# Routed experts two pairs at a time, with the down products two places behind and gathers twelve pairs ahead

### What does this kernel compute?

```python
logits = x @ router_w.T                       # 4096 tokens, E = 64 experts
topk_w, topk_ids = top_k(softmax(logits), 8)  # normalised to sum 1
pos = position of each (token, k) within its expert;  valid = pos < 64
xb = x_buf.reshape(64, 64, 128)               # 64 slots of each expert, gathered rows
g = einsum('ecd,edf->ecf', xb, w_gate)        # f = 96
u = einsum('ecd,edf->ecf', xb, w_up)
h = silu(g) * u
y = einsum('ecf,efd->ecd', h, w_down)
routed = segment_sum(y[safe] * (flat_w * valid), tok)
out = routed + (silu(x @ ws_gate) * (x @ ws_up)) @ ws_down
```

### What does the change do?

Two pairs become one step of the loops of all engines, 16 steps in place of 32. A step's gate and up products fill one PSUM bank (4 x 128 columns), so that one copy, one silu and one VectorE product serve two pairs; the weighing stays one instruction for each expert, and the scatter one for each pair. `hexp` gets three buffers. TensorE does the transposes of step i, the up products of step i - 1 and the down products of step i - 3, which is two steps behind the up products. GpSimd starts 12 gathers before the first scatter in place of 8; its loop and its 32 gathers and 32 scatters are otherwise the same.

```diff
--- before.py
+++ after.py
@@ -33,7 +33,7 @@
 E0, K0N, F0, CAP = 64, 8, 96, 64
 EP = E0 // 2
 EP_EARLY = 12
-AHEAD = 8
+AHEAD = 12
 ROW = D + E0
 NKEY = T * K0N
 NEG = -3.0e38
@@ -1373,9 +1373,9 @@
         wd_e = sb("wd_early", [F0, 2 * EP_EARLY, D], where=AB)
         wsgu_sb = sb("wsgu_sb", [P, 2 * F0], where=AB)
         wsd_sb = sb("wsd_sb", [F0, D], where=AB)
-        xgT = [sb(f"xgT{b}", [P, P], where=AB) for b in range(2)]
-        sil = [sb(f"sil{b}", [F0, P], where=AB) for b in range(2)]
-        hexp = [sb(f"hexp{b}", [F0, P], where=AB) for b in range(2)]
+        xgT = [sb(f"xgT{b}", [P, 2 * P], where=AB) for b in range(2)]
+        sil = [sb(f"sil{b}", [F0, 2, P], where=AB) for b in range(2)]
+        hexp = [sb(f"hexp{b}", [F0, 2, P], where=AB) for b in range(3)]
         A = scope()
         SA = StageA(sb, sem, A)
         A.close()
@@ -1414,40 +1414,64 @@
             k = 2 * (pair - EP_EARLY)
             return wgu_l[:, k:k + 2], wd_l[:, k:k + 2]
 
-        def expert_silu(act, m):
-            act.wait_ge(s_["gu_mm"], m + 1)
-            if m >= 2:
-                act.wait_ge(s_["hexp_sb"], m - 1)
-            nc.scalar.activation(sil[m % 2][:, :], bank[2 + m % 2][0:F0, 0:P], ACT.Silu).then_inc(s_["sil_sb"], 1)
-
-        def expert_weigh(dve, m):
-
-            dve.wait_ge(s_["y_mm"], m + 1)
-            for h in range(2):
-                part = slice(h * CAP, (h + 1) * CAP)
-                w = rows_all[part, m * ROW + D + 2 * m + h:m * ROW + D + 2 * m + h + 1]
-                ins = nc.vector.tensor_scalar(y_all[part, m * D:(m + 1) * D], bank[4 + m % 2][part, 0:D], w, None, ALU.mult)
-            ins.then_inc(s_["y_sb"], 1)
-
-        def expert_up(pe, m):
-            wgu, _ = late_early(m)
-            pe.wait_ge(s_["xgT_sb"], m + 1)
-            if m >= 2:
-                pe.wait_ge(s_["hexp_sb"], m - 1)
-            for gu in range(2):
+        def gate_up(i):
+            return bank[2 + i % 2][0:F0, :].rearrange("f (p g c) -> f p g c", p=2, g=2)
+
+        def two_copy(act, i):
+            act.wait_ge(s_["xgT_mm"], i + 1)
+            nc.scalar.copy(xgT[i % 2][:, :], bank[i % 2][:, 0:2 * P]).then_inc(s_["xgT_sb"], 1)
+
+        def two_silu(act, i):
+            act.wait_ge(s_["gu_mm"], i + 1)
+            if i >= 2:
+                act.wait_ge(s_["hexp_sb"], i - 1)
+            nc.scalar.activation(sil[i % 2][:, :, :], gate_up(i)[:, :, 0, :], ACT.Silu).then_inc(s_["sil_sb"], 1)
+
+        def two_product(dve, i):
+            dve.wait_ge(s_["sil_sb"], i + 1)
+            if i >= 3:
+                dve.wait_ge(s_["y_mm"], i - 2)
+            nc.vector.tensor_tensor(hexp[i % 3][:, :, :], sil[i % 2][:, :, :], gate_up(i)[:, :, 1, :], ALU.mult).then_inc(s_["hexp_sb"], 1)
+
+        def two_weigh(dve, i):
+            dve.wait_ge(s_["y_mm"], i + 1)
+            for p in range(2):
+                m = 2 * i + p
                 for h in range(2):
-                    ins = nc.tensor.matmul(bank[2 + m % 2][0:F0, gu * P + h * CAP:gu * P + (h + 1) * CAP], wgu[:, h, gu, :],
-                                           xgT[m % 2][:, h * CAP:(h + 1) * CAP], start=True, stop=True)
+                    part = slice(h * CAP, (h + 1) * CAP)
+                    w = rows_all[part, m * ROW + D + 2 * m + h:m * ROW + D + 2 * m + h + 1]
+                    ins = nc.vector.tensor_scalar(y_all[part, m * D:(m + 1) * D], bank[4 + i % 2][part, p * D:(p + 1) * D], w, None, ALU.mult)
+                ins.then_inc(s_["y_sb"], 1)
+
+        def two_transpose(pe, i):
+            for p in range(2):
+                m = 2 * i + p
+                pe.wait_ge(gathered[m % 8], 16 * (m // 8 + 1))
+                ins = nc.tensor.transpose(bank[i % 2][:, p * P:(p + 1) * P], rows_all[:, m * ROW:m * ROW + D], ident[:, :])
+            ins.then_inc(s_["xgT_mm"], 1)
+
+        def two_up(pe, i):
+            pe.wait_ge(s_["xgT_sb"], i + 1)
+            if i >= 2:
+                pe.wait_ge(s_["hexp_sb"], i - 1)
+            for p in range(2):
+                wgu, _ = late_early(2 * i + p)
+                for gu in range(2):
+                    for h in range(2):
+                        at = p * 2 * P + gu * P + h * CAP
+                        ins = nc.tensor.matmul(bank[2 + i % 2][0:F0, at:at + CAP], wgu[:, h, gu, :],
+                                               xgT[i % 2][:, p * P + h * CAP:p * P + (h + 1) * CAP], start=True, stop=True)
             ins.then_inc(s_["gu_mm"], 1)
 
-        def expert_down(pe, m):
-            _, wd = late_early(m)
-            pe.wait_ge(s_["hexp_sb"], m + 1)
-            if m >= 2:
-                pe.wait_ge(s_["y_sb"], m - 1)
-            for h in range(2):
-                ins = nc.tensor.matmul(bank[4 + m % 2][h * CAP:(h + 1) * CAP, 0:D], hexp[m % 2][:, h * CAP:(h + 1) * CAP], wd[:, h, :],
-                                       start=True, stop=True)
+        def two_down(pe, i):
+            pe.wait_ge(s_["hexp_sb"], i + 1)
+            if i >= 2:
+                pe.wait_ge(s_["y_sb"], 2 * (i - 1))
+            for p in range(2):
+                _, wd = late_early(2 * i + p)
+                for h in range(2):
+                    ins = nc.tensor.matmul(bank[4 + i % 2][h * CAP:(h + 1) * CAP, p * D:(p + 1) * D], hexp[i % 3][:, p, h * CAP:(h + 1) * CAP],
+                                           wd[:, h, :], start=True, stop=True)
             ins.then_inc(s_["y_mm"], 1)
 
         C.pair = pair
@@ -1611,12 +1635,11 @@
             shared_down(B, 1)
 
 
-            for m in range(EP):
-                act.wait_ge(s_["xgT_mm"], m + 1)
-                a.copy(xgT[m % 2][:, :], bank[m % 2][:, 0:P]).then_inc(s_["xgT_sb"], 1)
-                if m >= 1:
-                    expert_silu(act, m - 1)
-            expert_silu(act, EP - 1)
+            for i in range(EP // 2 + 1):
+                if i < EP // 2:
+                    two_copy(act, i)
+                if i >= 1:
+                    two_silu(act, i - 1)
             C.act(act)
 
 
@@ -1654,14 +1677,11 @@
             dve.wait_ge(s_["slot_index"], 1)
             v.tensor_scalar(tok_row[:, :], dest_row[:, :], 3, None, ALU.logical_shift_right).then_inc(s_["slot_index"], 1)
 
-            for m in range(EP):
-                dve.wait_ge(s_["sil_sb"], m + 1)
-                if m >= 2:
-                    dve.wait_ge(s_["y_mm"], m - 1)
-                v.tensor_tensor(hexp[m % 2][:, :], sil[m % 2][:, :], bank[2 + m % 2][0:F0, P:2 * P], ALU.mult).then_inc(s_["hexp_sb"], 1)
-                if m >= 1:
-                    expert_weigh(dve, m - 1)
-            expert_weigh(dve, EP - 1)
+            for i in range(EP // 2 + 2):
+                if i < EP // 2:
+                    two_product(dve, i)
+                if i >= 2:
+                    two_weigh(dve, i - 2)
             C.dve(dve)
 
 
@@ -1698,16 +1718,15 @@
             pe.wait_ge(s_["ysh_sb"], B)
             t.transpose(bank[6][0:CAP, 0:E0], slot_key[:, :], ident[0:E0, 0:E0]).then_inc(s_["slotT_mm"], 1)
             pe.wait_ge(s_["early_weights"], 16 * 3)
-            for m in range(EP + 2):
-                if m == EP_EARLY:
-                    pe.wait_ge(s_["late_weights"], 16 * 12)
-                if m < EP:
-                    pe.wait_ge(gathered[m % 8], 16 * (m // 8 + 1))
-                    t.transpose(bank[m % 2][:, 0:P], rows_all[:, m * ROW:m * ROW + D], ident[:, :]).then_inc(s_["xgT_mm"], 1)
-                if 1 <= m <= EP:
-                    expert_up(pe, m - 1)
-                if m >= 2:
-                    expert_down(pe, m - 2)
+            for i in range(EP // 2 + 3):
+                if i < EP // 2:
+                    two_transpose(pe, i)
+                if 1 <= i <= EP // 2:
+                    if 2 * (i - 1) == EP_EARLY:
+                        pe.wait_ge(s_["late_weights"], 16 * 12)
+                    two_up(pe, i - 1)
+                if i >= 3:
+                    two_down(pe, i - 3)
             C.pe(pe)
 
 
```

### What did one profiled run look like?

How to read it: one execution, slowest core, us unless ns; L and a number is a source line. 1 busy time by engine, 2 the same in 40 slices (tenths; PEclk the granted TensorE clock), 3 DMA queues, 4 the chain that set the end, 5 groups by cost and what they waited for, 6 DMA issues and landing times.

```text
span 711.9 us, 10292 instructions
## 1 busy us (share of the span) xinstructions
PE 598.6 (84%) x3267; PEld 469.1 (66%) x3267; DVE 437.0 (61%) x1448; ACT 279.8 (39%) x561; POOL 418.2 (59%) x395
## 2 busy tenths in 40 slices
PE   5999998387399982669999999989999899999773
PEld 4888897234378772447777767767777687777552
DVE  2456787699444437245576677657666776676652
ACT  3465664234022212524345245253362453542330
POOL 6354444549677773742855875766658757444370
PEclk9999999579555556687999999999999999999996
DMA  3797485497122214400300300303003000000000
GB/s 115 179 303 289 174 323 189 177 205 146 38 63 65 65 57 167 160 38 0 119 0 2 133 1 25 109 1 119 14 0 133 1 0 17 1 15 2 0 16 15
DMA packets 46949, 61.89 MB, mean 87 GB/s; under 512 B 12883, under 2 KB 39604, under 8 KB 45876
## 3 DMA queue, kind: packets, MB, share of 16 engines
q1 hardware_dynamic: 44340, 56.08, 24.7%
q0 software_dynamic: 2560, 5.23, 2.6%
HBM read 35.10 MB, written 24.13 MB: 83 GB/s over the span
## 4 chain that ended last, share of the span: by engine, by line
PE 45%; DVE 22%; ACT 8%; issue 8%; POOL 7%; DMA 3%; SPq 0%; DVEq 0%; POOLq 0%; ACTq 0%
PE pair L1203 5%; PE pair L1439 5%; PE pair L1205 4%; PE pair L1204 4%; DVE c_g L1071 4%; POOL c_acc L853 3%; DVE cand L1638 3%; DVE keyT L1640 2%; PE pair L1449 2%; PE pair L1312 2%; ACT c_sg L935 2%; PE pair L1299 2%; PE pair L1304 2%; PE pair L1706 1%; PE pair L467 1%
## 5 line engine op out<-in xcount | busy, mean ns | idle before, releaser
L853 POOL TENSOR_TENSOR c_acc<-c_acc,c_g 128x1024 f32<-128x1024 f32 x56 | 133.5, 2385 | 74.4 <-DVE c_g L1071 73.7
L935 ACT ACTIVATE c_sg<-pair 128x512 f32<-128x512 f32 x128 | 76.1, 595 | 153.2 <-PE pair L1205 152.3
L1071 DVE SCALAR_TENSOR_TENSOR c_g<-pair,c_comb,c_sg 128x256 f32<-128x256 f32 x224 | 97.0, 477 | 57.4 <-ACT c_sg L935 55.3
L1203 PE MATMUL pair<-c_w_hi,c_x3h 128*128 128x512 f32 x256 | 111.1, 434 | 9.6 <-DVE c_g L1071 7.5
L1204 PE MATMUL pair<-c_w_lo,c_x3h 128*128 128x512 f32 x256 | 101.9, 398 | 0.0
L1205 PE MATMUL pair<-c_w_hi,c_x3l 128*128 128x512 f32 x256 | 101.8, 398 | 0.0
L1203 PEld LDWEIGHTS pair<-c_w_hi,c_x3h 128*128 128x128 f32 x256 | 49.0, 192 | 29.1 <-DVE c_g L1071 19.9
L1205 PEld LDWEIGHTS pair<-c_w_hi,c_x3l 128*128 128x128 f32 x256 | 48.8, 190 | 11.6
L1204 PEld LDWEIGHTS pair<-c_w_lo,c_x3h 128*128 128x128 f32 x256 | 49.2, 192 | 7.4
L1523 POOL DMA_INDIRECT rows_all<-token_rows,tok_row x32 | 31.2, 976 | 13.2 <-issue 8.2
L1528 POOL DMA_INDIRECT routed_rows<-x1T_all,dest_row x32 | 32.3, 1011 | 10.2 <-issue 9.0
(11 more groups left out here) (336 smaller groups left out, 1518.0 us busy)
## 6 DMA issues: line engine op xcount, KB each, us to landing
routed_rows<-rows_all SPq DMA_DIRECT2D x8, 2048.0 KB
c_c<-routed_rows SPq DMA_DIRECT2D x7, 2048.0 KB, 7.9
token_rows<-a_xw SPq DMA_DIRECT2D x8, 384.0 KB, 3.3
a_x<-in_L_attn_x SPq DMA_DIRECT2D x8, 256.0 KB, 3.2
base_all<-a_xw SPq DMA_DIRECT2D x8, 256.0 KB, 3.8
c_c<-routed_rows SPq DMA_DIRECT2D x4, 512.0 KB, 5.3
out<-c_outb SPq DMA_DIRECT2D x8, 256.0 KB, 5.3
wgu_late<-in_L_ffn_w_gate SPq DMA_DIRECT2D x4, 480.0 KB, 7.8
```

Source lines behind the costliest of these rows:

```text
L853: g.tensor_tensor(acc, acc, b[f"g{e % 2}"][:, :, :], ALU.add).then_inc(s["acc"], 1)
L935: a_.activation(b[f"sg{q % 2}"][:, :, :], self.pair[q % 2][:, :, H1:2 * H1], SIG).then_inc(s["sig"], 1)
L1071: ins = v.scalar_tensor_tensor(out=dst[:, j, :], in0=self.pair[q % 2][:, x, 0:H1], scalar=b[f"comb{uf}"][:, j * E1 + e:j * E1 + e + 1], in ...
L1203: t.matmul(dst, w_hi, x_hi, start=start, stop=False)
```

### How fast was the old version?

| | |
|---|---|
| time, median of 3 | 713.84 us (713.34 to 717.76) |
| profiled execution | 714.03 us, span 711.9 us |
| PE, DVE, ACT, POOL busy | 598.6, 437.0, 279.8, 418.2 us |
| granted clock of TensorE, mean | 0.88 |
| stage of the routed experts | from the first gather at 185.97 us to the last scatter at 268.23 us |

### Did it help?

About level: a run takes 0.49% more time than it did.

The changed kernel takes 718.69 us (median of 28), the kernel before 715.60 us in the same comparison: ratio 1.0049, 95% interval 1.0029 to 1.0069. The medians are 3.1 us apart; the middle of the ratio corresponds to 3.5 us. Single executions of either kernel spread over 7 to 10 us (712.42 to 722.36 us before, 716.78 to 723.33 us after). The profiled execution of the changed kernel took 722.77 us with a span of 721.0 us, which is near the top of that spread. The spans of this profile and of the one before are therefore not subtracted; the stage of the experts is.

A forecast was written before the change was run, and what follows sets the result against it. The prediction took GpSimd's 64 back-to-back indirect DMAs to bound the stage where the change acts. It added 1.0 us at the start and nothing at the tail to 713.84 us, about 715, and predicted 714.8 us, range 712 to 718.

The forecast's parts named there:

- GpSimd sets the end; faster engines only wait longer for gathers: Stage of the experts: GpSimd's 64 indirect DMAs, about 1.30 us each, fill its 83.2 us; work taken off PE, ACT, DVE saves nothing.
- The first scatter waits about 1.5 us against 0.46, so +1.0 us: Start of the stage: first weighed rows near 203.8 us, GpSimd ready near 202.3, so the stage lengthens by 1.0 us.
- The forecast's sum for TensorE: Start of the stage: pair 7's gather lands near 197.7 us; after transposes, up and down products PE ends near 203.0.
- The last rows come before GpSimd asks for them, so the tail costs nothing: End of the stage: last gather lands near 255 us, last rows come near 267.2, before GpSimd asks near 269.
- The strongest way to the other side: Next stage: TensorE, in longer unbroken runs, gets full clock earlier; about 2 us less, 712 us; no separate chance given.

### Why the prediction failed: a scatter in the middle was late, not the last one

The prediction was 714.8 us with a range of 712 to 718, for a slowdown of 1.0 us. Measured were 718.69 us and a ratio of 1.0049 (1.0029 to 1.0069). It was right that the time stays within 1% and goes up; the size was too small, and the time lies just above the range. Of the 3.9 us between forecast and median, 1.8 us are in the starting number: the forecast added to 713.84 us, the median of three executions, where 28 executions gave 715.60 us. The rest is the slowdown, 3.1 us by the medians where 1.0 us was forecast.

**The main cause of the outcome.** GpSimd issues 32 gathers and 32 scatters one after the other and sets the end of the stage. In the changed kernel it stood still for rows that came late: 2.02 us before the first scatter, 0.79 and 1.54 us before the scatters of pairs 24 and 26, where 0.30 us is usual. The kernel before had one gap of 0.76 us, before its first scatter, with the rows long there. Net of the usual gap that is 1.72 + 0.49 + 1.24 = 3.45 us against 0.46. Less 0.27 us, since more gathers now run in a row at 1.25 us and more scatters at 1.29 us, where a gather and a scatter by turns take 2.60 us, the stage is 2.72 us longer (85.96 against 83.24 us), or 0.38% of the time. That lies inside the measured interval. With the down products put back to one step behind the up products, all else as changed, the gaps vanished, the stage took 82.52 us and the kernel 0.998 (0.9953 to 1.0007) of the time before. With the down products still two steps behind and 16 gathers ahead in place of 12, the gaps vanished as well, with a stage of 82.22 us and 0.9994 (0.9959 to 1.0028). So the main cause is the depth of the down products, counted in steps of two pairs, against a lead of 12 gathers.

**"GpSimd sets the end; faster engines only wait longer for gathers."** Right. ScalarE, VectorE and TensorE got less work or fewer hand-overs, and the pace of 1.30 us per issue stayed. With the gaps removed, by 16 gathers ahead or by the nearer down products, the two-pair kernels have stages of 82.2 and 82.5 us, and the kernel before with 12 gathers ahead has one of 82.54 us. Two pairs at a time therefore gain nothing that can be measured here.

**"The first scatter waits about 1.5 us against 0.46, so +1.0 us."** Right in kind, short by 0.26 us: net of the usual gap the wait was 1.72 us. That it came so near is in part luck, as errors of both signs partly cancel. The first weighed rows were forecast 17.8 us after the first gather and came after 17.4. GpSimd was forecast ready after 16.3 us and was ready after 16.6. And the hand-over from VectorE to GpSimd was left out: the first pair's rows were ready near 205.4 us and the scatter started at 206.26 us, 0.88 us later. The forecast's sum for TensorE does not come out of its own pieces either. From the landing of pair 7, 11.7 us after the first gather, two transposes (0.50 us), two pairs' up products (2.46) and their down products (1.26) end at 15.9 us, where it said 17.0. Measured were 16.6, since TensorE was still busy with the up products of step 1 and began these transposes about 0.7 us after the landing.

**"The last rows come before GpSimd asks for them, so the tail costs nothing."** This is the step that failed: the tail cost 1.73 us, more than the whole forecast slowdown of 1.0 us. The forecast compared the last rows with the last scatters. That comparison holds: the last weighing ended near 269.5 us, 81.5 us after the first gather where 81.2 were forecast, and pair 31's scatter had no extra gap. But with 12 gathers ahead a queue of 13 scatters stands behind the last gather, and its middle was not looked at. The rows of pair 24 need the transposes of pairs 30 and 31, hence the last gather, and the rows of pair 26 need one more whole step. The lines of the changed kernel in time show it:

```profile
257.13 0.47 PE L1450 MATMUL pair<-ident,rows_all 128*128 128x128 f32 x1 [0.73 <-DMA rows_all<-token_rows,tok_row]
...
260.04 1.12 PE L1473 MATMUL pair<-wd_late,hexp 96*64 96x128 f32 x8
...
261.21 1.46 DVE L1443 TENSOR_SCALAR x1T_all<-pair,rows_all 64x128 f32<-64x128 f32 x4 [0.23 <-PE pair L1473]
262.72 0.98 POOL L1552 DMA_INDIRECT routed_rows<-x1T_all,dest_row  x1 [0.79 <-DVE x1T_all L1443]
263.84 1.98 PE L1473 MATMUL pair<-wd_late,hexp 96*64 96x128 f32 x16
...
265.01 4.45 DVE L1443 TENSOR_SCALAR x1T_all<-pair,rows_all 64x128 f32<-64x128 f32 x12 [0.24 <-PE pair L1473]
266.52 0.98 POOL L1552 DMA_INDIRECT routed_rows<-x1T_all,dest_row  x1 [1.54 <-DVE x1T_all L1443]
```

The transpose of pair 31 waits for the last gather until 257.13 us. The down products of pairs 24 and 25 follow at 260.04, those of pairs 26 and 27 only at 263.84, behind another set of up products. The scatter of pair 26 could have been issued at 265.28 us (264.00 + 0.98 + 0.30) and went out at 266.52. After that the last twelve weighings come in one run and GpSimd no longer catches up: it is the bottleneck, so 1.73 us lost in the middle are lost at the end.

**The strongest way to the other side, a clock that rises earlier and gives back 2 us in the next stage,** did not come. No row stood behind its 2 us. The granted clock was 0.50 in the stage in both kernels. In the first 20 us after it, it was 0.50 and 0.58 in two profiles of the changed kernel, against 0.65 in both of the kernel before. The opposite, a lasting loss there, is not shown either: from the last scatter to the third sum of routed rows the changed kernel took 108.3 us in one profile and 105.5 us in the other, the kernel before 105.5 and 105.0 us. The two-pair kernels without gaps, with 16 gathers ahead and with the down products one step behind, took 108.0 and 108.3 us there, each at a clock of 0.50 at its start, and still their ratios to the kernel before are 0.9994 and 0.998. So three of four profiles of two-pair kernels show about 108 us, and none of three profiles of one-pair kernels more than 106.6. That two-pair steps leave the slower start of the next stage behind them more often is therefore not excluded. The kernel with the nearer down products bounds it: its interval ends at 1.0007, or 0.5 us, with a stage 0.7 us shorter than before, so that at most about 1.2 us are lost behind the stage.

**What stays open.** The ratio's middle corresponds to 3.5 us (the medians are 3.1 apart) and the stage explains 2.7. The rest of about 0.8 us is smaller than the half width of the interval (0.0020, or 1.4 us), and no run separates it from the spread or from a loss behind the stage.

**How near the edge 12 ahead is.** With 8 gathers ahead the changed kernel took 783.32 us and a stage of 147.53 us, since each step of two pairs then holds a full loop of gather, landing, products, weighing and scatter, 9.60 us against the 5.2 us of four issues. The rise from 8 to 12 in the change was thus needed by its own steps of two pairs with the down products two steps behind. Whether 8 would do with the down products one step behind, no run shows.

### What carries over to other kernels?

When one engine issues a queue in program order and is the bottleneck, compare for every entry, not only for the first and the last, when it is due and when its data can be there; each wait of that engine moves the end. The depth of a software pipeline and the lead of its loads have to be chosen together: a step more behind, with steps twice as large, asks for more gathers ahead or for the down products nearer. Making the other engines cheaper gains nothing while that queue is full.

### What did the runs show of the hardware?

- An indirect transfer of 128 rows holds GpSimd for about 1.25 to 1.32 us from start to start when nothing holds it, in every kernel here, gather and scatter alike: with all gaps at 0.30 us, 64 of them took 82.2 to 82.5 us.
- From the end of the weighing on VectorE to the start of the waiting scatter on GpSimd 0.78 to 0.88 us passed (261.94 to 262.72 us and 205.38 to 206.26 us in the changed kernel, 225.94 to 226.76 us with 8 gathers ahead), more than the 0.23 us from TensorE's products to VectorE. A pipeline that hands work to an indirect transfer should count it.
- A gather of 128 rows of 768 bytes, the last of the changed kernel, landed 2.63 us after its start on GpSimd. The Trainium skill, "DMA: Bandwidth & Descriptors", section "Anatomy of one DMA — SWDGE (gpsimd) path", gives a fit of about 2.0 us plus bytes over 436e3 for a transfer issued by GpSimd, an estimate of 2.2 us for these 98,304 bytes. The trace is 0.4 us above it.
- Two profiles of one program differ by 2.8 us in a part of the next stage (108.3 and 105.5 us) with granted clocks of 0.50 and 0.58 at its start. A difference of a few us between two single profiles is no evidence until it is placed in the stage that changed.
